# Attention with column-packed weighted values, a ring of three score buffers and key taps moved between engines

**Profile.** How to read it: one execution, slowest core, us unless ns; L and a number is a source line. 1 busy time by engine, 2 the same in 40 slices (tenths; PEclk the granted TensorE clock), 3 DMA queues, 4 the chain that set the end, 5 groups by cost and what they waited for, 6 DMA issues and landing times. The chain is left out here.

```text
span 830.3 us, 9974 instructions
## 1 busy us (share of the span) xinstructions
PE 629.1 (76%) x2711; PEld 381.9 (46%) x2711; DVE 620.8 (75%) x1660; ACT 460.1 (55%) x1084; POOL 81.3 (10%) x68
## 2 busy tenths in 40 slices
PE   4798899899889863443332735899999999999666
PEld 2365555556555522332111311556666666666332
DVE  1687788778778436999997186598889888888257
ACT  3578777787877543443222210556655565565365
POOL 0000000000000000000000000133333333332000
PEclk9799999999999875555555566999999999999899
DMA  5001101001010003000000000000000000001000
GB/s 205 0 2 38 39 0 38 4 34 38 0 39 1 0 12 38 1 1 1 2 11 11 16 1 0 0 1 1 0 0 0 0 0 0 0 2 45 2 2 25
DMA packets 12553, 12.64 MB, mean 15 GB/s; under 512 B 7475, under 2 KB 10701, under 8 KB 12393
## 3 DMA queue, kind: packets, MB, share of 16 engines
q1 hardware_dynamic: 12329, 11.70, 5.0%
q10 hardware_dynamic: 192, 0.58, 0.2%
HBM read 10.23 MB, written 1.98 MB: 15 GB/s over the span
## 5 line engine op out<-in xcount | busy, mean ns | idle before, releaser
L1095 ACT ACTIVATE at_prob<-banks,at_bias 128x512 f32<-128x512 f32 x128 | 86.8, 683 | 92.9 <-DVE at_bias L1180 92.9
L1052 PEld LDWEIGHTS banks<-at_pT,at_vd 128*32 128x32 f32 x1024 | 109.2, 110 | 24.8 <-issue 23.5
L1037 PE MATMUL banks<-at_kc,at_QT 128*128 128x512 f32 x256 | 118.4, 605 | 1.5 <-DVE at_V L1203 1.5
L1052 PE MATMUL banks<-at_pT,at_vd 128*32 128x128 f32 x1024 | 117.8, 273 | 1.0 <-DVE at_pT L1184 1.0
L1139 POOL TENSOR_TENSOR at_kc<-at_kc,at_kl 128x512 f32<-128x512 f32 x32 | 40.5, 1267 | 632.5 <-DVE at_kc L1168 632.5
L1184 DVE STREAM_TRANSPOSE at_pT<-at_prob 128x1024 f32<-128x1024 f32 x64 | 79.3, 1240 | 14.0 <-ACT at_prob L1095 14.0
L1176 DVE TENSOR_REDUCE at_mx<-banks 128x2 f32<-128x1024 f32 x64 | 78.2, 1221 | 4.9 <-PE banks L1037 2.8
L1037 PEld LDWEIGHTS banks<-at_kc,at_QT 128*128 128x128 f32 x256 | 46.0, 189 | 53.7 <-issue 47.9
L334 PE MATMUL banks<-l_x,l_params 128*128 128x512 f32 x128 | 60.6, 618 | 2.8 <-DVE l_x L484 2.8
L341 PE MATMUL banks<-l_h,l_params 128*128 128x256 f32 x256 | 58.9, 383 | 0.0
L593 PE MATMUL banks<-dtw_R,consts 32*32 32x1 f32 x210 | 27.5, 198 | 36.6 <-DVE dtw_R L670 36.4
(11 more groups left out here) (240 smaller groups left out, 1167.4 us busy)
## 6 DMA issues: line engine op xcount, KB each, us to landing
l_params<-in_l SPq DMA_DIRECT2D x8, 774.5 KB, 4.4
params<-in_params SPq DMA_DIRECT2D x1, 1473.5 KB, 11.6
consts<-in_consts ACTq DMA_DIRECT2D x1, 550.0 KB, 4.7
x_rows<-in_x SPq DMA_DIRECT2D x1, 512.0 KB, 5.6
out<-out_rows SPq DMA_DIRECT2D x2, 256.0 KB, 2.5
scratch_heads<-at_oh SPq DMA_DIRECT2D x8, 56.0 KB
at_oT<-scratch_heads SPq DMA_DIRECT2D x1, 448.0 KB
dtw_D<-scratch_dist SPq DMA_DIRECT2D x2, 174.0 KB, 5.2
```

The lines of the kernel that those rows point to most:

```text
L1037: nc.tensor.matmul(psS[p][:, c], QT[:, k % B, q0:q0 + P], kc[:, k % BODY], start=True, stop=True).then_inc(s.S, 1)
L1052: m = nc.tensor.matmul(psO[k % 2][0:G4 * DH, 0:P], vd[:, k % 2, r], pT[:, k % 2, :, r * Q32:(r + 1) * Q32], start=(r == 0), stop=(r == NR ...
L1095: nc.scalar.activation(prob[:, p, c], psS[p][:, c], ACT.Exp, bias=bias[:, p, c:c + 1], scale=float(SCALE), accum_out=sums[:, bass.ds(col, ...
```

**Old kernel.**

| | us |
|---|---|
| median of three executions | 832.54 |
| the three executions | 829.79, 834.36, 832.54 |
| span of the profiled execution, first to last instruction | 830.3 |
| PE busy in it | 629.1 (76%) |
| DVE busy | 620.8 (75%) |
| ACT busy | 460.1 (55%) |
| POOL busy | 81.3 (10%) |
| mean granted TensorE clock | 0.859 of full |

**Task.**

```python
Q = (query @ Wq.T + bq).reshape(b, s, h, dh).transpose(0, 2, 1, 3)   # K and V alike
scores = jnp.einsum('bhqd,bhkd->bhqk', Q, K) / np.sqrt(dh).astype(np.float32)
x = scores.transpose(0, 2, 1, 3).reshape(b * s, h, s)
x = lax.conv_general_dilated(x, conv_w, window_strides=(1,), padding=[(KS // 2, KS // 2)],
                             dimension_numbers=('NCW', 'OIW', 'NCW'))
x = x + conv_b[None, :, None]
scores = x.reshape(b, s, h, s).transpose(0, 2, 1, 3)
weights = jax.nn.softmax(scores, axis=-1)
out = jnp.einsum('bhqk,bhkd->bqhd', weights, V).reshape(b, s, e)
return out @ Wo.T + bo
```

**Patch.** Weighted values of four units (a group) go into one bank, each unit into its own 32 partitions, with the four units' matmuls of one block taken in turn; a quarter of a group stands between the scores of later units, so `pT` and `vd` hold eight units. Scores use three pairs of banks instead of two. The program is unrolled instead of looped. Each tap is applied once per head to both batches on ScalarE (three instructions of 1,024 elements for two units), and both additions are GpSimd's. The scale goes into the taps, the maximum is taken negated, and the bias of the exponential is one GpSimd instruction, where VectorE had two. The heads are put in order by TensorE with selection matrices `sel` (512 more columns of constants) instead of by transfers. Several buffers now share storage.

```diff
-               pick=2 * P, diag4=4 * DH, lower=E * E)
+               pick=2 * P, diag4=4 * DH, lower=E * E, sel=2 * B * 4 * 32)
...
+    sel = np.zeros((2, B, 4, DH, 2, B, 4, 2, 2, DH))
+    for par, b, q, hh, d in itertools.product(range(2), range(B), range(4), range(2), range(DH)):
+        sel[hh, b, q, d, par, b, q, par, hh, d] = 1
+    put("sel", sel.reshape(P, -1))
...
-        BODY = 4
+        GROUP = 4
+        GROUPS = UNITS // GROUP
+        HALVES = UNITS * 2
...
+        RING = 3
+        LAG_T = 2
+        AHEAD = 3
...
-        vd = sb("vd", [P, 2, NR, G4 * DH])
-        kc = sb("kc", [P, BODY, S])
-        kl = sb("kl", [P, 2, S])
...
-        mx, mb, bias = (sb(n, [P, 2, 2]) for n in ("mx", "mb", "bias"))
+        cw = sb("cw", [P, 3 * H])
+        kl = [[g.sq, g.rs, sb("kl02", [P, B, S])], [sb(f"kl1{t}", [P, B, S]) for t in range(3)]]
+        kc = sb("kc", [P, RING, B, S])
+        vd = sb("vd", [P, 2 * GROUP, NR, G4 * DH])
+        prob = sb("prob", [P, RING, 2, S])
+        pT = sb("pT", [P, 2 * GROUP, NC, S])
+        mx, bias = sb("mx", [P, RING, 2]), sb("bias", [P, RING, 2])
...
+        oh = sb("oh", [P, GROUPS, P])
+        s = g.sem_set("at", "k q KT nrep v Vd Va kl kc S mx bias exp T vd O oh rsum turned rT on ob o")
+        psS = [g.psum[:, 2 * i:2 * i + 2] for i in range(RING)]
+        psO = g.ps[6:8]
+        VB = (4, 5, 6, 7, 6, 7, 6, 7)
+        nrep = pT[:, 6:8].rearrange("p u c q -> p u (c q)").rearrange("p u (r k) -> p u r k", k=P)
+        rexp = kc[:, 0].rearrange("p b (c k) -> p (b c) k", k=P)
...
+                def scores(n):
+                    o, b = place(n)
+                    for p in range(2):
+                        m = 2 * n + p
+                        if p == 0:
+                            pe.wait_ge(s.kc, 2 * n + 2)
+                        if m >= RING:
+                            pe.wait_ge(s.exp, m - RING + 1)
+                        for c in range(2):
+                            q0 = (2 * p + c) * P
+                            last = nc.tensor.matmul(psS[m % RING][:, c], QT[:, b, q0:q0 + P], kc[:, o % RING, b],
+                                                    start=True, stop=True)
+                        last.then_inc(s.S, 1)
+
+                def weighted(i, rows):
+                    for r in rows:
+                        for u in range(GROUP):
+                            last = nc.tensor.matmul(psO[i % 2][u * 32:(u + 1) * 32, 0:P], vd[:, (i * GROUP + u) % (2 * GROUP), r],
+                                                    pT[:, (i * GROUP + u) % (2 * GROUP), :, r * Q32:(r + 1) * Q32],
+                                                    start=(r == 0), stop=(r == NR - 1))
+                    if rows[-1] == NR - 1:
+                        last.then_inc(s.O, 1)
...
+                pe.wait_ge(s.Vd, 2)
+                scores(0)
...
+                for n in range(1, UNITS):
+                    scores(n)
+                    i, q = (n - 1) // GROUP - 1, (n - 1) % GROUP
+                    if i >= 0:
+                        if q == 0:
+                            pe.wait_ge(s.T, 2 * GROUP * (i + 1))
+                            pe.wait_ge(s.vd, GROUP * (i + 1))
+                            if i >= 2:
+                                pe.wait_ge(s.oh, i - 1)
+                        weighted(i, range(4 * q, 4 * q + 4))
+                weighted(GROUPS - 2, range(12, 16))
+                pe.wait_ge(s.T, HALVES)
+                pe.wait_ge(s.vd, UNITS)
+                pe.wait_ge(s.oh, GROUPS - 2)
+                weighted(GROUPS - 1, range(NR))
+                pe.wait_ge(s.rsum, 2)
+                for b in range(B):
+                    for c in range(NC):
+                        last = nc.tensor.transpose(g.ps[b][:, c * P:(c + 1) * P], rexp[:, b * NC + c], g.C("ident"))
+                    last.then_inc(s.turned, 1)
+                pe.wait_ge(s.oh, GROUPS)
+                sel = g.C("sel").rearrange("p (k b g m) -> p k b g m", k=2, b=B, g=G4)
+                for b in range(B):
+                    for q in range(G4):
+                        for par in range(2):
+                            for j in range(4):
+                                last = nc.tensor.matmul(g.ps[2 + b][j * 32:(j + 1) * 32, q * P:(q + 1) * P],
+                                                        sel[:, par, b, q], oh[:, 2 * j + par], start=(par == 0),
+                                                        stop=(par == 1))
+                    last.then_inc(s.turned, 1)
+                for b in range(B):
+                    pe.wait_ge(s.ob, b + 1)
+                    nc.tensor.matmul(g.ps[4 + b], g.G("aWo"), ob[:, b], start=True, stop=True).then_inc(s.o, 1)
...
             @block.scalar
             def _(act):
-                def taps(i, k):
...
+                def tap(o, t):
+                    if t == 0 and o >= 2:
+                        act.wait_ge(s.kc, 4 * (o - 1))
+                    nc.scalar.activation(kl[o % 2][t][:], KT[:, :, t:t + S], ACT.Identity,
+                                         scale=cw[:, o * 3 + t:o * 3 + t + 1]).then_inc(s.kl, 1)
+
+                def exps(m):
+                    o, b = place(m // 2)
+                    act.wait_ge(s.bias, m + 1)
+                    if m >= RING:
+                        act.wait_ge(s.T, m - RING + 1)
+                    for c in range(2):
+                        col = (b * NC + m % 2 * 2 + c) * H + o
+                        last = nc.scalar.activation(prob[:, m % RING, c], psS[m % RING][:, c], ACT.Exp,
+                                                    bias=bias[:, m % RING, c:c + 1], accum_out=sums[:, col:col + 1])
+                    last.then_inc(s.exp, 1)
+
+                def heads(i):
+                    act.wait_ge(s.O, i + 1)
+                    nc.scalar.activation(oh[:, i], psO[i % 2][:, 0:P], ACT.Identity).then_inc(s.oh, 1)
...
+                act.wait_ge(s.KT, 3)
+                for o in range(2):
+                    for t in range(3):
+                        tap(o, t)
...
+                for n in range(UNITS):
+                    exps(2 * n)
+                    if n + 4 < UNITS:
+                        for t in ((0, 1), (2,))[n % 2]:
+                            tap((n + 4) // 2, t)
+                    exps(2 * n + 1)
+                    if n >= 9 and n % GROUP == 1:
+                        heads(n // GROUP - 2)
+                heads(GROUPS - 2)
+                heads(GROUPS - 1)
+                for b in range(B):
+                    act.wait_ge(s.turned, b + 1)
+                    nc.scalar.activation(rT[:, b], g.ps[b], ACT.Identity).then_inc(s.rT, 1)
+                for b in range(B):
+                    act.wait_ge(s.on, b + 1)
+                    nc.scalar.activation(ob[:, b], on[:, b], ACT.Identity, bias=g.G("abv")).then_inc(s.ob, 1)
...
+                def add_first(n):
+                    o, b = place(n)
+                    pool.wait_ge(s.kl, 3 * o + 2)
+                    if o >= RING:
+                        pool.wait_ge(s.S, 2 * (n - 2 * RING) + 2)
+                    nc.gpsimd.tensor_tensor(kc[:, o % RING, b], kl[o % 2][0][:, b], kl[o % 2][1][:, b], ALU.add
+                                            ).then_inc(s.kc, 1)
+
+                def add_second(n):
+                    o, b = place(n)
+                    pool.wait_ge(s.kl, 3 * o + 3)
+                    pool.wait_ge(s.kc, 2 * n + 1)
+                    nc.gpsimd.tensor_tensor(kc[:, o % RING, b], kc[:, o % RING, b], kl[o % 2][2][:, b], ALU.add
+                                            ).then_inc(s.kc, 1)
+
+                def limits(m):
+                    o, b = place(m // 2)
+                    cb = g.G("conv_b")[:, o:o + 1]
+                    pool.wait_ge(s.mx, m + 1)
+                    nc.gpsimd.tensor_scalar(bias[:, m % RING], mx[:, m % RING], cb, cb, ALU.subtract, ALU.add
+                                            ).then_inc(s.bias, 1)
+
+                def diagonal(n):
+                    o, b = place(n)
+                    if b == 0:
+                        pool.wait_ge(s.Vd, 4)
...
+                        pool.wait_ge(s.Va, 4)
+                    if n >= 2 * GROUP:
+                        pool.wait_ge(s.O, n // GROUP - 1)
+                    nc.gpsimd.tensor_tensor(vd[:, n % (2 * GROUP)].rearrange("p r (g d) -> p r g d", g=G4),
+                                            V[:, b, :, o * DH:(o + 1) * DH].unsqueeze(2
...
+                for n in range(UNITS):
+                    limits(2 * n)
+                    if n + AHEAD < UNITS:
+                        add_first(n + AHEAD)
+                    limits(2 * n + 1)
+                    if n + AHEAD < UNITS:
+                        add_second(n + AHEAD)
+                    if n >= 1:
+                        diagonal(n - 1)
+                diagonal(UNITS - 1)
...
-                def first_tap(i, k):
-                    dve.wait_ge(s.k1, i * (2 * BODY) + (2 * k + 1))
```

(127 more changed lines are left out.)

61 lines of the change are left out of this document (7 added, 54 removed).

**Effect.** Change in run time: -7.1%.

The changed kernel takes 773.89 us (median of four executions, 768.43 to 777.44); the kernel before, measured with it, took 832.9 us. The ratio is 0.9288, with a 95% interval of 0.9239 to 0.9338: 59 us less. The profiled execution is the slowest of the four, 777.44 us; its span is 775.4 us against 830.3 before.

A forecast was written before the change was run, and what follows sets the result against it. TensorE bound the units before, at 7.24 us; afterwards three engines would lie close together, at a 5.9 us period. Sum: 832.5 - 42 (period) + 9 (ending) + 4 (start) = 804 us, range 782 to 842.

The forecast's parts named there:

- a lower demand: Attention units: VectorE keeps two maxima and two transposes per unit, 4.9 us.
- the period: Attention units: 5.9 us per unit instead of 7.24 us, over 31 units 42 us less.
- ScalarE was given 5.3 to 5.6 us: Attention units: four exponentials with sum reads, 3.5 us, plus one and a half taps, up to 2.0 us.
- TensorE's weighted values were put at half: Attention units: four column groups cut 3.68 us to about 1.9 us, so TensorE needs about 5.6 us.
- a bias that stands in GpSimd's queue: Attention units: a bias may wait behind up to two long GpSimd instructions; 0.3 us added, period 5.9 us.
- the ending: Attention's end: transfer wait of 1.74 us goes; 64 selection matmuls and an unoverlapped last group cost about 9 us more.
- The start: Attention's start: two GpSimd additions instead of one and more constants to load, about 4 us more.
- The forecast for the other side: Attention: column groups do not overlap, TensorE keeps 7.4 us per unit, about 855 us; slower by over 0.5%: chance 0.14.
- a selection at full length: Attention's end, if column groups do not overlap: the selection matmuls run unpacked, 15 us.

**Why the prediction was right in direction and wrong in size.**

The prediction was 804 us, from 782 to 842; the kernel took 773.9 us, below the range.

The main cause of the 59 us is the shorter period of the units, one head of one batch each: 31 of them took 226.0 us before and 160.6 us after, 65.4 us less. As predicted, TensorE was the bound, and packing takes most of the weighted values off it: they went from 3.68 to 1.08 us a unit. With all of them in one column group, and everything else as changed, they took 3.68 us again and the kernel 845.8 us. The Trainium skill, "TensorEngine Tiling (Array Packing)", section Key Properties, says that different tiles can execute weight loads and matmuls in parallel; the trace agrees, with four records starting within about 20 ns where before each started 109 ns after the last.

Not seen in the prediction: how much hangs on the work taken from VectorE. It counted that only as a lower demand. With the first addition of the taps and the bias of the exponential back on VectorE, but packing kept, the kernel took 837.8 us against 833.6 before, with VectorE busy for 19.57 of 20 us at a period of 7.10 us. About 0.9 us of each unit there are two-element instructions of VectorE that stood until a GpSimd instruction ended. So the gain needs both parts in this kernel. What packing alone would bring to the kernel before was not run; its VectorE was busy for about 6.4 us of each 7.24 us unit, which by estimate leaves at most 0.8 us a unit to gain. The third pair of score banks is worth 21 of the 59 us (794.9 us without it).

The step that failed is the period. The prediction put 5.9 us a unit; it was 160.56 / 31 = 5.18 us on the mean and 5.11 in the steady part. The difference of 0.72 us, 31 times, is 22 of the 30 us missed. Two of its terms were too high, and a third was of another kind:

- ScalarE was given 5.3 to 5.6 us, by adding the mean lengths of the exponential (683 ns) and of the read of its sum (197 ns), and up to 1.37 us for a tap. The exponential and the read overlap, so that exponentials that wait for nothing start 0.66 us apart, and a tap takes 1.14 to 1.16 us. ScalarE's busy share says 16.87 / 20 x 5.11 = 4.3 us. The overlap holds in little for VectorE: 18.24 / 20 x 5.11 = 4.7 us, not 4.9.
- TensorE's weighted values were put at half, 1.9 us, for fear of the issue of 32 weight loads and matmuls; they took 1.08 us, and TensorE needed 4.65 us a unit instead of 5.6. With two column groups at a time they took 1.54 us, TensorE was full at 5.10 us a unit, and the kernel took 779.7 us, which is not to be told from the changed one. Had ScalarE or TensorE needed what was forecast, a period of 5.11 us could not have been reached.
- 0.3 us was added for a bias that stands in GpSimd's queue. That wait is real, and its size was fair, as the period of 5.11 us is 0.4 us over VectorE's 4.7. But it is not an addition to the longest engine: it is part of a chain that closes over ScalarE and GpSimd every 10.22 us, two units. With GpSimd's building of the block-diagonal values moved out of that chain, the period was 4.65 us and the kernel took 762.3 us.

The overlap on ScalarE, from the timeline of the changed kernel:

```profile
601.40 0.68 ACT L1124 ACTIVATE at_prob<-banks,at_bias 128x512 f32<-128x512 f32 x1
601.97 0.20 ACT L1124 ACTIVATION_READ_ACCUMULATOR at_prob<-banks,at_bias 128x1 f32 x1
602.06 0.68 ACT L1124 ACTIVATE at_prob<-banks,at_bias 128x512 f32<-128x512 f32 x1
```

Another 8 us of the miss is the ending: it was put at 9 us more and cost 0.6 us more. The selection and the last group were packed too, 3.70 and 5.37 us for 128 records each, and the wait for the transfers had gone.

The start was put at 4 us more. In the profiled execution it cost 2.2 us within the attention, and 0.7 to 4.8 us in six variants of the changed kernel. Another 3.7 us stand ahead of the attention, of which 1.0 us is the later landing of the first inputs (TensorE starts at 7.39 instead of 6.35 us) while the larger constants load. The rest is not shown to come from the change. Four groups of matmuls that were not changed, between 10 and 24 us, are 2.5 us longer in sum than before, at a granted clock of 0.50 (1.2 GHz) in the last part, from 20.0 to 23.6 us, against 0.77 for the same part before. And in those six variants, with the same constants, the attention's first projection started at 523.9 to 525.6 us, against 524.6 before and 528.2 here.

A loss that was not foreseen is 4.2 us behind the attention, where no instruction was changed. There TensorE was granted a lower clock than before, in windows of equal length (before first, then after):

```profile
781.00:800.00 19.00, 12.08 (x48) 6.51 (x49) 6.99 (x19) 10.82 (x28) 0.00 (x0) 1.00 0.00 1
```

```profile
722.00:741.00 19.00, 13.15 (x45) 7.22 (x46) 5.53 (x14) 10.12 (x27) 0.00 (x0) 0.87 0.00 0
```

The 4.2 us stand in four groups of matmuls, from whose starts to the next it is 0.3, 1.4, 1.2 and 1.4 us longer than before. One of them (before first, then after):

```profile
788.58 1.88 PE L1305 MATMUL banks<-nT,params 128*128 128x512 f32 x4
```

```profile
729.83 3.28 PE L1284 MATMUL banks<-nT,params 128*128 128x512 f32 x4
```

From 729.20 to 732.94 us the granted clock was 0.54, close to the lower level of 1.2 GHz, and it was 1.00 before; ahead of this stretch TensorE had stood idle for 2.79 us in both kernels. What made the clock fall was not tried.

The forecast for the other side, 855 us if column groups do not overlap, was a fair price, though its terms, 832.5 + 11 + 15, add to 858: without packing of the weighted values the kernel took 845.8 us. The forecast also counted 15 us for a selection at full length, which stayed packed in that run and took 3.7 us.

**What to carry to other kernels.**

When one engine is back to back, look up how close the next ones stand before pricing its relief: here taking back either the packing of TensorE's work or the relief of VectorE took back all of the 59 us. Take an engine's demand from its busy share over a steady stretch or from distances between starts, not from sums of mean lengths, which overlap. And when no engine is full after a change, look for a chain that closes over two in-order queues; exchanging two instructions in one of them was worth another 11.6 us (773.9 to 762.3).

**What the runs showed of the hardware.**

Neighbours in the program need not alternate between column groups for a part of the overlap: with the units put one after another, eight records of one group ahead of eight of the next, 32 records took 2.46 us, where a distance of 109 ns throughout would have made 32 x 0.109 = 3.5 us. The starts at the borders (30 and 79 ns apart by turns) look as if records of two groups ran one among the other; no run settles in which order they were issued.

VectorE's `tensor_scalar` on two elements in SBUF takes 227 to 231 ns where no GpSimd instruction is running as it starts, and up to 1,189 ns where one is: with the bias back on VectorE, 30 of 79 of them from 560 to 700 us met one and each ended 22 to 27 ns after it. The Trainium skill, "SBUF — State Buffer", section Who interferes with whom, says that VectorE's two-port modes and GpSimd exclude each other for a whole instruction; the trace fits it, as the 1.19 us instruction ended at 626.59 with GpSimd's at 626.56, but it does not show the mode of the instruction. Maxima from PSUM and the block transposes, the only VectorE instructions left in the changed units, kept their 1.2 us while GpSimd was busy for 17.32 of 20 us.
